# Routing tables of a two-layer mixture of experts by value and row key, with one one-hot pair of each token tile on ScalarE

## What was changed

- The expert numbers are no longer found. The chosen logits are replaced by a mark (match_replace, against a list of the largest K padded with a very low number), and one comparison of the marked copy with the logits gives the chosen experts. The logits tensor gets 8 - K columns more, which hold the very low number.
- Each expert's row is turned into a key (a constant minus the row), which is zero for experts not chosen. A second round of maxima over the keys gives the K rows of each token, in order of rows and no more of logits. The owner of each row tile is worked out after the first maps.
- ScalarE builds the one-hot pair of choice 4 in layer 0: absolute differences of an iota and the index, and then relu(1 - |difference|), for the second matrix scaled by the token's number.
- Exponentials are taken of all logits, and the weights of the K choices are picked behind the last expert tile, by comparing keys, a multiply and a sum.
- TensorE's shared matmuls of layer 0 stand in another order: four hidden pieces ahead of the ranks instead of five, two between ranks and maps and two among the maps, four shared outputs among the maps and four behind them.

```diff
@@ -232,7 +234,8 @@
     NB = DS * 2
     U = 8
     POOL_CHOICES = ((5,), ())
-    MAP_SLOTS = K0 + len(POOL_CHOICES[0])
+    ACT_CHOICES = ((4,), ())
+    MAP_SLOTS = K0 + len(POOL_CHOICES[0]) + len(ACT_CHOICES[0])
     R = 4
     assert DC == P and DI == 2 * P and DM == 2 * P and L == 2 * P and B == 4 and H1 == P
     assert TILES0 % U == U - 1 and TILES1 % U == U - 1
...
@@ -509,8 +516,8 @@
 
             if ly.i == 1:
                 return j % 2 * ly.K + k
-            pools = POOL_CHOICES[0]
-            return ly.K + pools.index(k) if k in pools and j % 2 else k
+            others = POOL_CHOICES[0] + ACT_CHOICES[0]
+            return ly.K + others.index(k) if k in others and j % 2 else k
 
         def moe_norm(ly, j):
             return norm_count(f"moe{ly.i}", j)
...
@@ -524,9 +531,12 @@
         LOGIT_BANK = (5, 0)
         BASE_BANK = ((1, 2, 5, 6), (3, 4, 5, 6))
         DECAY_BANK = (2, 4)
-        EARLY = 5
-        OUTS_AHEAD = 3
-        N_CONSTS = 19
+        EARLY = 4
+        LOWEST = -3.0e38
+        MARK = 3.0e38
+        ROW_TOP = 1 << 14
+        assert TILES0 * P < ROW_TOP
+        N_CONSTS = 20
 
         block = stack.enter_context(nc.Block())
 
...
@@ -640,6 +650,7 @@
             const(pool.tensor_copy(fill_f[:], count_i[:]))
             const(pool.iota(count_i[:], pattern=[[P, NT]], base=0, channel_multiplier=1))
             const(pool.tensor_copy(tokid[:], count_i[:]))
+            const(pool.tensor_scalar(minus_tok[:], tokid[:], -1.0, None, ALU.mult))
             assert made[0] == N_CONSTS
 
 
...
@@ -845,6 +856,23 @@
                 act.wait_ge(a.shT_ones, c + 1)
                 act.activation((shT, shT_late)[c][0:HH, em], bank[0:HH, 3 + n % 2], ACT.Relu,
                                bias=sb1[:, em // 2, em % 2:em % 2 + 1]).then_inc(layers[0].s.sh_made, 1)
+
+            def act_choice(ly, j, k):
+
+                ls, slot, n = ly.s, map_slot(ly, j, k), 4 * (j * len(ACT_CHOICES[0]) + ACT_CHOICES[0].index(k))
+                if j >= 2:
+                    act.wait_ge(ls.map_used, (j - 2) * ly.K + k + 1)
+                if n:
+                    act.wait_ge(ls.act_hot_made, n)
+                act.activation(slot_hot[:, slot, :], iota_f[:], ACT.Abs, bias=ly.slot_f[:, j, k:k + 1],
+                               scale=-1.0).then_inc(ls.act_hot_made, 1)
+                act.activation(tile_tok[:, slot, 0:ly.tiles], iota_f[:, 0:ly.tiles], ACT.Abs,
+                               bias=ly.tile_f[:, j, k:k + 1], scale=-1.0).then_inc(ls.act_hot_made, 1)
+                act.wait_ge(ls.act_hot_made, n + 2)
+                act.activation(slot_hot[:, slot, :], slot_hot[:, slot, :], ACT.Relu, bias=1.0,
+                               scale=-1.0).then_inc(ls.act_hot_made, 1)
+                act.activation(tile_tok[:, slot, 0:ly.tiles], tile_tok[:, slot, 0:ly.tiles], ACT.Relu,
+                               bias=tokid[:, j:j + 1], scale=minus_tok[:, j:j + 1]).then_inc(ls.act_hot_made, 1)
 
             for ly in layers:
                 ls = ly.s
...
@@ -892,13 +920,17 @@
                     for n in range(1, EARLY):
                         shared_hidden(n)
                 act.wait_ge(ls.shifted, 1)
-                act.activation(ly.wexp, ly.wexp, ACT.Exp).then_inc(ls.exped, 1)
+                act.activation(ly.above, ly.above, ACT.Exp).then_inc(ls.exped, 1)
                 if ly.i == 0:
-                    for n in range(EARLY, 2 * NSH * 2):
+                    for n in range(EARLY, EARLY + 2):
                         shared_hidden(n)
-                if ly.i == 1:
-                    all_exp = flat(full, NT * E1, NT * E1)
-                    act.activation(all_exp, all_exp, ACT.Exp).then_inc(ls.exped, 1)
+                    act.wait_ge(a.shT_ones, 2)
+                    act.wait_ge(ls.hot_made, 1)
+                    for j in range(NT):
+                        for k in ACT_CHOICES[0]:
+                            act_choice(ly, j, k)
+                        if j < 2:
+                            shared_hidden(EARLY + 2 + j)
 
                 def transpose_out(t0, u):
                     act.wait_ge(lp.xgT_psum, t0 + (ly.done + u + 1))
...
@@ -1184,20 +1216,23 @@
                     shared_gate_up(1, 1, 0)
                     shared_gate_up(1, 1, 1)
                 if ly.i == 0:
-                    for n in range(EARLY, 2 * NSH * 2):
+                    for n in range(EARLY, EARLY + 2):
                         shared_hidden(n)
-                    for j in range(OUTS_AHEAD):
-                        shared_out(ly, j)
                 for j in range(NT):
-                    if ly.i == 0 and 1 <= j <= NT - OUTS_AHEAD:
-                        shared_out(ly, j + OUTS_AHEAD - 1)
+                    if ly.i == 0 and 1 <= j <= 2:
+                        shared_hidden(EARLY + 1 + j)
+                    elif ly.i == 0 and 3 <= j <= 6:
+                        shared_out(ly, j - 3)
                     for k in range(ly.K):
                         n = j * ly.K + k
                         pools = POOL_CHOICES[ly.i]
                         if k in pools:
                             pe.wait_ge(ls.pool_hot_made, 2 * (j * len(pools) + pools.index(k) + 1))
+                        elif k in ACT_CHOICES[ly.i]:
+                            acts = ACT_CHOICES[ly.i]
+                            pe.wait_ge(ls.act_hot_made, 4 * (j * len(acts) + acts.index(k) + 1))
                         else:
-                            own = [c for c in range(ly.K) if c not in pools]
+                            own = [c for c in range(ly.K) if c not in pools + ACT_CHOICES[ly.i]]
                             pe.wait_ge(ls.hot_made, 2 * (j * len(own) + own.index(k) + 1))
                         slot = map_slot(ly, j, k)
                         pe.matmul(bank[:, 0, 0:ly.tiles], slot_hot[:, slot, :], tile_tok[:, slot, 0:ly.tiles],
...
@@ -1210,8 +1245,8 @@
                 pe.transpose(bank[0:1, 7, 0:P], owner[:], ident[:]).then_inc(ls.owner_psum, 1)
                 if ly.i == 1:
                     pe.wait_ge(a.sh_half, 6)
-                    for j in range(4, NT):
-                        shared_out(ly, j)
+                for j in range(4, NT):
+                    shared_out(ly, j)
 
                 def rows_in(t0, u):
                     pe.wait_ge(lp.gathered[u % R], slot_count(ly, t0, u, 1))
...
@@ -1565,45 +1602,38 @@
                 E, K = ly.E, ly.K
                 dve.wait_ge(ls.logits_psum, 1)
                 dve.wait_ge((s.l0_in, s.l1_in)[ly.i], (96, 80)[ly.i])
-                link(dve.tensor_tensor(ly.logits, bank[:, LOGIT_BANK[ly.i], 0:NT * E].rearrange("p (j e) -> p j e", e=E),
+                link(dve.tensor_tensor(ly.logits[:, :, 0:E],
+                                       bank[:, LOGIT_BANK[ly.i], 0:NT * E].rearrange("p (j e) -> p j e", e=E),
                                        (rbias0, rbias1)[ly.i][:].unsqueeze(1).to_broadcast([P, NT, E]), ALU.add))
                 for j in range(NT):
-                    ins = dve.max(top[:, j, :], ly.logits[:, j, :])
+                    ins = dve.max(top[:, j, :], ly.logits[:, j, 0:E])
                 link(ins)
+                link(dve.memset(top[:, :, K:], LOWEST))
                 for j in range(NT):
-                    ins = dve.max_index(topi[:, j, :], top[:, j, :], ly.logits[:, j, :])
+                    ins = dve.match_replace(ly.cut[:, j, :], top[:, j, :], ly.logits[:, j, :], MARK)
                 link(ins)
-                largest = top[:, :, 0:1]
-                ins = dve.tensor_tensor(ly.wexp, top[:, :, 0:K], largest.to_broadcast([P, NT, K]), ALU.subtract)
-                all_exp = flat(full, NT * E1, NT * E1).rearrange("p (j e) -> p j e", e=E1)
-                if ly.i == 1:
-                    ins = dve.tensor_tensor(all_exp, ly.logits, largest.to_broadcast([P, NT, E]), ALU.subtract)
-                ins.then_inc(ls.shifted, 1)
-                link(dve.tensor_copy(topf[:], topi[:]))
-
-                link(dve.tensor_tensor(ly.hot, iota_f[:, 0:E].unsqueeze(1).unsqueeze(1).to_broadcast([P, NT, K, E]),
-                                       topf[:, :, 0:K].unsqueeze(3).to_broadcast([P, NT, K, E]), ALU.is_equal))
-                with nc.allow_low_precision(reason="sums of zeros and one one"):
-                    dve.tensor_reduce(ly.chosen.rearrange("p (j e) -> p j e", e=E),
-                                      ly.hot.rearrange("p j k e -> p j e k"), AX.X, ALU.add).then_inc(ls.chosen_made, 1)
+                dve.tensor_tensor(ly.chosen.rearrange("p (j e) -> p j e", e=E), ly.cut[:, :, 0:E], ly.logits[:, :, 0:E],
+                                  ALU.not_equal).then_inc(ls.chosen_made, 1)
+                dve.tensor_tensor(ly.above, ly.logits[:, :, 0:E], top[:, :, 0:1].to_broadcast([P, NT, E]),
+                                  ALU.subtract).then_inc(ls.shifted, 1)
 
                 dve.wait_ge(ls.rank_psum, 2)
```

(67 more changed lines are left out.)

## The program it belongs to

```python
# layer 0, flat is 1024 x 256, TOP_K = 6, 32 experts
logits = flat @ router_w + router_b
probs = jax.nn.softmax(logits, axis=-1)
topk_p, topk_i = jax.lax.top_k(probs, TOP_K)
topk_p = topk_p / jnp.sum(topk_p, axis=-1, keepdims=True)
gates = jnp.zeros((T, NUM_ROUTED)).at[jnp.arange(T)[:, None], topk_i].add(topk_p)
out = shared_out + sum_e gates[:, e, None] * (relu(flat @ w1[e] + b1[e]) @ w2[e] + b2[e])
# layer 1, xt is 1024 x 256, TOPK = 2, 16 experts
logits = xt @ Wr.T + bias
topk_val, topk_idx = jax.lax.top_k(jax.nn.softmax(logits, axis=-1), TOPK)
w = topk_val / (jnp.sum(topk_val, axis=-1, keepdims=True) + EPS)
y = silu(xt @ Wg[e]) * (xt @ Wu[e]) @ Wd[e]                  # for each expert e
out = silu(xt @ sWg) * (xt @ sWu) @ sWd + sum over the chosen e of w * y
```

## Where the time went without the edit

| | before |
|---|---|
| median of 3 runs | 583.94 us (583.27 to 585.29) |
| the profiled execution's own time | 586.24 us |
| its span | 584.5 us, 8967 instructions |
| TensorE matmuls busy | 434.2 us (74%) |
| VectorE busy | 363.4 us (62%) |
| ScalarE busy | 208.4 us (36%) |
| GpSimd busy | 283.4 us (48%) |

### Profiler output for the unedited kernel

The page is one execution under the profiler, slowest core; times in us unless marked ns, Lnnn a source line. Parts: engine busy times, 40 slices in busy tenths (PEclk is TensorE's granted clock), DMA queues, the critical chain, the costliest instruction groups (busy, mean ns, idle before and its releaser), DMA issues.

```text
span 584.5 us, 8967 instructions
## 1 busy us (share of the span) xinstructions
PE 434.2 (74%) x1925; PEld 291.5 (50%) x1926; DVE 363.4 (62%) x898; ACT 208.4 (36%) x483; POOL 283.4 (48%) x292
## 2 busy tenths in 40 slices
PE   5971776776669895999999999985548565999800
PEld 3320222232235373888988888953324323777600
DVE  3857999999986875334333333338568377455522
ACT  2393555555523301333333333335112130444300
POOL 3126777676721055545444444327776024655073
PEclk9975899999987896999999999998556666999955
DMA  7998720000006102444444456624778301455633
GB/s 202 196 194 185 161 68 0 1 0 0 0 1 216 55 2 57 124 145 126 135 134 127 134 129 129 129 81 130 221 211 234 113 1 22 135 150 126 129 116 100
DMA packets 59632, 64.52 MB, mean 110 GB/s; under 512 B 8542, under 2 KB 53912, under 8 KB 59480
## 3 DMA queue, kind: packets, MB, share of 16 engines
q1 hardware_dynamic: 51256, 41.42, 25.6%
q0 software_dynamic: 8352, 22.82, 16.8%
HBM read 46.65 MB, written 17.56 MB: 110 GB/s over the span
## 4 chain that ended last, share of the span: by engine, by line
PE 48%; DVE 18%; issue 14%; POOL 11%; DMA 5%; ACT 2%; DVEq 1%; SPq 1%; POOLq 0%; ACTq 0%
POOL got L732 10%; PE bank L1252 8%; DVE state L1410 7%; PE bank L1234 6%; PE bank L1235 6%; PE bank L1256 5%; PE bank L1221 4%; PE bank L1276 3%; PE bank L964 3%; DMA got<-y_rows,row_i 2%; PE bank L1238 2%; PE bank L1102 2%; PE bank L1082 2%; ACT bank L808 2%; DVE prod L1418 1%
## 5 line engine op out<-in xcount | busy, mean ns | idle before, releaser
L721 POOL DMA_INDIRECT xg<-xn_rows,tok_of x110 | 104.3, 948 | 107.5 <-PE bank L1221 94.3
L661 POOL TENSOR_TENSOR inflow<-du,b_sb 128x512 f32<-128x512 f32 x64 | 79.7, 1267 | 31.4 <-ACT b_sb L804 31.4
L732 POOL DMA_INDIRECT got<-y_rows,row_i x64 | 61.6, 962 | 46.8 <-DMA y_rows<-yt 28.0
L1662 DVE COPY yt<-bank 128x256 f32<-128x256 f32 x110 | 46.5, 423 | 58.1 <-PE bank L1235 55.7
L907 ACT COPY xgT<-bank 128x256 f32<-128x256 f32 x110 | 41.0, 372 | 105.9 <-PE bank L1221 105.8
L1410 DVE TENSOR_TENSOR_SCAN state<-bank,inflow 128x512 f32<-128x512 f32 x64 | 75.0, 1218 | 2.0 <-POOL inflow L661 2.0
L995 PE MATMUL bank<-prod,ident 128*128 128x512 f32 x128 | 61.9, 607 | 0.7 <-DVE prod L1418 0.7
L1252 PE MATMUL bank<-w,xgT 128*128 x316 | 61.5, 318 | 0.0
L808 ACT ACTIVATE bank<-delta,a_neg 128x510 f32<-128x510 f32 x64 | 44.1, 690 | 44.0 <-DVE state L1410 44.0
L1671 DVE TENSOR_TENSOR hid<-bank,b_bc 128x176 f32<-128x176 f32 x79 | 27.0, 342 | 43.5 <-PE bank L1252 43.5
L1503 DVE SCALAR_TENSOR_TENSOR xs<-got,wgt_g,xs 128x256 f32<-128x256 f32 x64 | 31.0, 485 | 32.4 <-DMA got<-y_rows,row_i 31.0
(11 more groups left out here) (217 smaller groups left out, 708.8 us busy)
## 6 DMA issues: line engine op xcount, KB each, us to landing
y_rows<-yt SPq DMA_DIRECT2D x110, 128.0 KB
w<-in_L_ffn_rw SPq DMA_DIRECT2D x8, 1408.0 KB, 20.8
b_bc<-in_L_ffn_rb SPq DMA_DIRECT2D x1, 2816.0 KB, 12.1
xn_rows<-xn SPq DMA_DIRECT2D x16, 128.0 KB, 7.4
wgu<-in_L_ffn_Wg SPq DMA_DIRECT2D x4, 512.0 KB, 4.5
wgu<-in_L_ffn_Wu SPq DMA_DIRECT2D x4, 512.0 KB, 4.7
wd<-in_L_ffn_Wd SPq DMA_DIRECT2D x2, 1024.0 KB, 7.6
xg<-xn_rows,tok_of POOLq DMA_INDIRECT x110, 3.2
```

The source lines that it names most:

```text
L661: pool.tensor_tensor(inflow[:, slot, h], du[:, h, cols(p)], b_sb[:, slot], ALU.mult).then_inc(s.inflow_made, 1)
L721: pool.indirect_dma_start(xg[:, t % R, :], None, ly.rows, bass.IndirectOffsetOnAxis(ap=tok_of[:, t:t + 1], axis=0)).then_inc(lp.gathered[t ...
L732: pool.indirect_dma_start(got[:, b, k, :], None, ly.y_rows, bass.IndirectOffsetOnAxis(ap=ly.row_i[:, j, k:k + 1], axis=0)).then_inc(ls.las ...
```

## Measured

Run time went up by 1.9%.

The changed kernel takes 594.26 us (median of 4 runs, 593.78 to 594.98), the kernel before 583.61 us beside it; the ratio is 1.0187 (95% interval 1.0147 to 1.0226). The profiled execution of the changed kernel took 593.78 us, with a span of 592.0 us.

The account below looks back on a forecast made before the run. In layer 0's routing VectorE and TensorE take turns; from the first expert tile on TensorE sets the pace. 583.9 us less 11 (layer 0) and 3 (layer 1) gave 569.9 us, range 565.5 to 575.5.

Parts of the forecast that it names:

- The selection gets shorter: Layer 0, VectorE around the ranks: 4.1 us earlier ahead of them, another 2.8 us behind them, not all usable by TensorE.
- Four shared outputs move into the wait for the first gather and fill it: Layer 0, TensorE behind the maps: outputs of 1.97 us each fill idle 4.24 and 1.10 us, running about 1.5 us beyond.
- layer 0's 11 us of gain: Layer 0's total: 4.1 us for the earlier ranks and 6.9 us for filled waits.
- ScalarE's pair costs nothing, at 1.3 us a tile: Layer 0's maps: ScalarE's four dependent steps for its one-hot pair were assumed to take 1.3 us a tile.
- My strongest way to the slower side: Layer 0's maps: ScalarE's steps exceed 3.5 us a tile, holding back the maps; about 587 us; slower given chance 0.02 overall.
- Four pairs a tile for VectorE instead of five end TensorE's short waits late in the maps: Layer 0's maps: VectorE making one pair fewer per tile ends TensorE's short waits late there; no separate size given.
- VectorE's three passes for the weights, 5.3 us behind layer 0's last tile, are hidden: Behind the last tile: softmax weights cost VectorE about 5.3 us more, but GpSimd's gathers back take far longer; counted nothing.
- Layer 1 gains 3 us, as its expansion of 1.55 us and smaller steps go: Layer 1's chain: expansion by comparison and smaller steps go, GpSimd's shared-expert work slows what VectorE does instead; 3 us counted.

## Looking back

### Why the prediction was wrong

I forecast 569.9 us, 14 us faster; measured were 594.26 us, 10.65 us slower. The main cause is TensorE's clock, which the new streams let fall to its lower level in layer 0's routing and hold there for about 37 us. With nothing changed but the place of two relus in ScalarE's stream, behind the next token tile's one-hot pair instead of ahead of it, the changed kernel took 571.48 us. That is 22.8 us less than with the relus ahead of the pair, 12.4 us less than the kernel before, and inside the range of 565.5 to 575.5 us that was forecast.

In what follows a hidden piece is one of eight groups of matmuls of the shared experts' first product (128 rows contracted, 512 columns), a shared output one of eight groups of their second (88 or 89 rows contracted, 256 columns), and the pair is the pair of one-hot matrices that ScalarE builds for each token tile.

Point by point:

- **The selection gets shorter.** Right. From the logits to the first one-hot VectorE takes 8.4 us instead of 15.7 (7.3 less; I had 4.1 ahead of the ranks and 2.8 behind them).
- **Four shared outputs move into the wait for the first gather and fill it.** Right in kind: the wait of 4.24 us is gone in the changed kernel's trace. But this was the first step that failed, by size: layer 0's 11 us of gain rest on it. I priced the outputs at 1.97 us each, a duration from rows at full clock, and took that clock for granted in an order of work that had not been run. They ran at half clock: 3.76 us for one, and 28.1 us busy for all eight, against 15.0 us when the relus stood behind the pairs. The first expert matmul started at 238.80 us, 9.2 us later than before (229.65 us) instead of 11 us sooner. (A smaller slip: four outputs at 1.97 us run 2.5 us beyond waits of 4.24 and 1.10 us, not 1.5.)
- **ScalarE's pair costs nothing, at 1.3 us a tile.** The size was right (1.34 us, from 193.73 to 195.07 us) and the step was wrong. ScalarE runs its stream in order. The pair of the second token tile stands behind a relu that waits for TensorE's hidden piece, and TensorE's next map waits for the pair: 1.74 us, and 1.85 us for the third tile. My strongest way to the slower side had the pair too slow; it was not slow but late.
- **Four pairs a tile for VectorE instead of five end TensorE's short waits late in the maps.** In part: the eight short waits of the last two tiles' maps, 1.7 us together, became one of 0.34 us at half clock in the changed kernel, and one of 0.48 and three of 0.16 us at full clock with the relus behind the pairs.
- **VectorE's three passes for the weights, 5.3 us behind layer 0's last tile, are hidden.** Right: from there to layer 1's logits it takes 83.26 us instead of 83.02.
- **Layer 1 gains 3 us, as its expansion of 1.55 us and smaller steps go.** The sum was right, 2.78 us from its logits to its map, but not the place. From the logits to the first one-hot VectorE took 11.39 us before and takes 11.23 us now; the other 2.6 us were gained behind it, in the maps. The 1.55 us were not the expansion's own price: over as many elements, the multiply behind the ranks took 0.43 us in the same trace. VectorE's operations are stretched where they meet GpSimd's products for the shared expert. Before, the second three of these products met the one-hots, three of which took 1.26 to 1.40 us instead of 0.25 to 0.30; now they meet the small steps of the selection. The chain in the changed kernel's layer 1:

```profile
484.66 1.18 DVE tile_end L1625
...
487.46 0.82 DVE row_i L1636
488.48 1.16 DVE slot_i L1638
```

How the clock fell, step by step. In the changed kernel TensorE waits 1.20 us for VectorE ahead of the first map, then does sparse maps, and the clock falls at about 196 us. The wait of 1.74 us stands between it and the next hidden piece, in which the clock comes back at about 203 us. The wait of 1.85 us follows at once, and by 207 us the clock is down again. What comes then is shared outputs and maps only, 30.75 us of work in 32 us, and the clock stays at 0.50 until about 244 us, 5 us behind the first expert matmul. With the relus behind the pairs, the clock falls at the same first place, and the hidden piece that follows without a wait brings it back for the rest of the routing. In the kernel before it fell too, at about 196 us behind a wait of 2.55 us, and was back at about 199 us, within three hidden pieces in a row.

That is what these executions show; it is no rule by which to foretell the clock. With the pair built by VectorE, a wait of 1.21 us ahead of the first map did not lower the clock, where 1.20 us did in the changed kernel. And in the kernel with two hidden pieces added, the earlier single piece behind the wait of 1.74 us took 3.70 us and did not bring the clock back.

That the clock costs the time apart from the waits is shown by adding work. With two more hidden pieces (128 rows contracted, 512 columns) among the maps and every wait left in, the kernel took 585.38 us, 8.9 us less. With the same time in two more shared outputs (88 or 89 rows contracted, 256 columns) it took 602.28 us, 8.0 us more; its clock stayed at 0.50 through the added work and the outputs behind it.

That it is the streams and not the new selection is shown by two more kernels. The changed kernel with TensorE's old order of shared work took 578.54 us; the kernel before with the new order alone took 591.26 us. ScalarE's pair is not the only thing that can lose the clock: with that pair built by VectorE the kernel took 583.97 us, as its clock fell later, at about 211 us, behind short waits at the end of the maps.

The 21.8 us between the spans of the changed kernel and of the one with the relus behind the pairs divide about so: 13.1 us in the shared outputs (28.1 less 15.0), 3.6 us in waits for ScalarE, 2.1 us in the hidden pieces (18.7 us busy less 16.6), and most of the rest in the first expert tiles, which start at half clock.

That the kernel with the relus behind the pairs came out inside the forecast range is in part luck. Against the one execution read of the kernel before, its path from layer 0's logits to the first expert matmul was 7.1 us shorter and its expert tiles 1.7 us, 8.8 us where I had put 11; layer 1's from logits to map was 2.5 us shorter where I had put 3. Another 2.6 us lay ahead of layer 0's logits, for which the forecast had no term; that execution of the kernel before ran 2.6 us above its median, so this may be scatter.

The Trainium skill, in "TensorE: Matmul & The Clock Gate", section "Part 1: The HAM clock gate", gives two levels for the clock and calls the lower one the default, which activity releases. The levels agree with this trace (0.50 and 1.00). That activity releases it holds here for two hidden pieces together and for the expert tiles, but not for the shared outputs, 13.86 us of them back to back. The same page, section "Seeing it yourself", tells of a clock seen stuck at a quarter for more than 50 us. This one stood at 0.50 for 37 us; that it was merely stuck would not explain the pair of kernels with added work, where the form of the matmuls decided.

Open: why the shared outputs do not bring the clock back, as they differ from the hidden pieces in more than one property and no run took these apart. Also open is why about the same waits lose the clock in one execution and not in another: each kernel's trace was read in one execution. The kernel without ScalarE's pair scatters over 6.9 us in 10 runs, and the kernel before over 6.1 us in 13.

### What to carry to other kernels

A matmul's duration taken from a trace holds for the clock of its stretch; when a change moves matmuls to where the engine may run dry, price them at both levels. Where a trace shows matmuls that do not bring the clock back, as the shared outputs here, leave no wait ahead of them, or put work that does bring it back between the wait and them. In an in-order stream, work that another engine needs next goes ahead of work that itself waits for that engine: here the place of two relus was worth 22.8 us.

### What the runs showed of the hardware that I had not expected

- Shared outputs, 88 or 89 rows contracted and 256 columns, never raised the clock in these traces, not in 13.86 us back to back. With no long wait ahead of them they kept it: from 200 to 222 us with the relus behind the pairs it stood at 1.00 over all eight.
- More matmuls can take less time: eight more passes of 512 columns in TensorE's stream made the changed kernel 8.9 us faster.
- Short waits can be enough to lose the clock: with the pair built by VectorE it fell at about 211 us behind one wait of 0.26 us and four of 0.16 us between single map matmuls, and with the new order of TensorE's work alone behind one of 0.47 us and four of 0.16 or 0.17 us. It did not fall behind one of 0.48 us and three of 0.16 us in the kernel with the relus behind the pairs. Where the line lies, the runs do not show.
- While GpSimd multiplied 128x512 elements (1.26 to 1.28 us each), two VectorE operations on 16 elements a partition took 1.24 us each, against 0.17 us before in the same place. The Trainium skill's "GPSIMD Engine Reference", section "1. Specifications", says that GpSimd shares its SBUF interfaces with VectorE and contends with some of its forms. The trace shows the contention; whether these operations are of the forms named there, no run shows.
